# Weights of four stages of a transformer kernel loaded in earlier stages, and the products of the cross attention moved to one engine

## The diff under test

The weights become objects whose buffers are made ahead of the stage and whose loads are handed to an earlier stage: those of the projection of block 0, of the cross attention and of the projection of block 1 to the first stage (19 loads), those of the first local layer, with its tables and constants, to the second attention, one for each of its last ten heads. The waits of the four stages for them go. In the cross attention the fourth product goes to VectorE in both places, GpSimd keeps only the small deviations of the norm, and at the first tile TensorE runs its four weight products before it waits for the bias rows. The normalized x of block 1 gets a buffer of its own.

```diff
 def load_and_normalize(..., later):
             sp.dma_start(scale2[:].rearrange("p a d -> p (a d)"), w["ln12"].broadcast_to([P, 4 * D])).then_inc(s["kept"], 16)
+            for dst, src in later:
+                sp.dma_start(dst, src).then_inc(s["kept"], 16)
             sp.wait_ge(s["table"], 1)
...
-            sp.wait_ge(s["kept"], 5 * 16)
+            sp.wait_ge(s["kept"], (5 + len(later)) * 16)
...
+class LocalWeights:
...
+    def loads(self):
+        w = self.w
+        return [(self.wqkv[:, 0, u], w["Wqkv"][0, :, u]) for u in range(NG)] + \
+            [(self.scales[:, 0].rearrange("p j c -> p (j c)"), w["scales"][0].broadcast_to([P, 4 * WD])),
+             (self.rot0[:], w["rot"]), (self.masks[:], w["wmask"]), (self.identb[:], w["identb"]),
+             (self.shift[:], w["shift"]), (self.last[:], w["last"])]
...
 def windowed_layers(nc, XF, ident, w, held):
         def attention_there(eng, l):
-            eng.wait_ge(weights[l % 2], 2 * 16 * (l // 2 + 1))
+            if l:
+                eng.wait_ge(weights[l % 2], 2 * 16 * ((l + 1) // 2))
...
         def _(sp):
-            load_attention(sp, 0)
-            for dst, name in ((rot0[:], "rot"), (masks[:], "wmask"), (identb[:], "identb"), (shift[:], "shift"),
-                              (last[:], "last")):
-                sp.dma_start(dst, w[name]).then_inc(s["loaded"], 16)
             load_ffn(sp, 0)
             load_attention(sp, 1)
             load_ffn(sp, 1)
...
-            pe.wait_ge(s["loaded"], 5 * 16)
...
 def project_heads(...):
         def _(sp):
-            for dst, name in ((wq, "wq"), (wk, "wk"), (wkv, "wkv"), (bq, "bq"), (bk, "bk")):
-                sp.dma_start(dst[:], w[pre + name]).then_inc(s["weights"], 16)
...
-            pe.wait_ge(s["weights"], NWT)
...
 def attend_all(..., later):
+                if h >= H - len(later):
+                    sp.dma_start(*later[h - H + len(later)]).then_inc(s["later"], 16)
+            sp.wait_ge(s["later"], 16 * len(later))
...
 def cross_attention(...):
-            sp.dma_start(biases[:, 0:3 * D], w["m_bin"].broadcast_to([P, 3 * D])).then_inc(s["weights"], 16)
...
-            pe.wait_ge(s["weights"], 80)
...
-                else:
+                for l in ls:
+                    pe.matmul(psQ[:, l, 0:3 * D], xT[:, j % 2, l], win[:], start=True, stop=False)
+                if j == 0:
                     pe.wait_ge(s["brows"], 3)
                 for l in ls:
-                    pe.matmul(psQ[:, l, 0:3 * D], xT[:, j % 2, l], win[:], start=True, stop=False)
                     mm = pe.matmul(psQ[:, l, 0:3 * D], ones[:], brows[:, 0:3 * D], start=False, stop=True)
...
             for j in range(TB):
-                pool.wait_ge(s["qkv"], j + 1)
-                if j:
-
-                    pool.wait_ge(s["o"], j)
-                pool.tensor_tensor(prod[:, POOLED], qkv[:, j % 2, POOLED:L, 0:D].broadcast_to([P, L, D]),
-                                   qkv[:, j % 2, :, D:2 * D], ALU.mult).then_inc(s["pool_prod"], 1)
-                if j:
-                    deviations(j - 1)
-                pool.wait_ge(s["pn"], j + 1)
-                pool.tensor_tensor(heads(prod[:, POOLED]), weights_of_values(POOLED), heads(qkv[:, j % 2, :, 2 * D:3 * D]),
-                                   ALU.mult).then_inc(s["pool_pv"], 1)
-            deviations(TB - 1)
+                deviations(j)
...
-                for l in range(POOLED):
+                for l in range(L):
                     d = dve.tensor_tensor(prod[:, l], qkv[:, b, l:l + 1, 0:D].broadcast_to([P, L, D]),
                                           qkv[:, b, :, D:2 * D], ALU.mult)
...
-                for l in range(POOLED):
+                for l in range(L):
                     d = dve.tensor_tensor(heads(prod[:, l]), weights_of_values(l), heads(qkv[:, b, :, 2 * D:3 * D]), ALU.mult)
```

More of the change, by code:

```diff
@@ L79, in tokens, with __init__, loads, load_and_normalize @@
     return ap.rearrange("b (t p) f -> p (b t) f", p=P)
-def load_and_normalize(nc, w, V, X, XN, ident, side, scale1, scale2, bias, joined, joined_b):
+class Weights:
+    def __init__(self, tile, w, pre, gather):
+        KV = 2 * D if gather else D
+        shapes = dict(wq=[P, D], wk=[P, D], wkv=[P, KV], bq=[P, 1], bk=[P, 1], bkv=[P, KV])
+        if gather:
+            shapes.update(ws=[P, H], bs=[P, H])
+        self.tiles = {name: tile(pre + "_" + name, shape) for name, shape in shapes.items()}
+        self.sources = {name: w[pre + name] for name in shapes}
+        self.sources["bkv"] = w[pre + "bkv"].broadcast_to([P, KV])
+        if gather:
+            self.sources["bs"] = w[pre + "bs"].rearrange("h a -> a h").broadcast_to([P, H])
+    def loads(self):
+        return [(self.tiles[name][:], self.sources[name]) for name in self.tiles]
+class CrossWeights:
+    def __init__(self, tile, w):
+        self.win, self.wout, self.biases = tile("m_win", [P, 3 * D]), tile("m_wout", [P, D]), tile("m_biases", [P, 4 * D])
+        self.upto = tile("m_upto", [P, P], BF16)
+        self.w = w
+    def loads(self):
+        w = self.w
+        return [(self.biases[:, 0:3 * D], w["m_bin"].broadcast_to([P, 3 * D])),
+                (self.biases[:, 3 * D:4 * D], w["m_bout"].broadcast_to([P, D])),
+                (self.win[:], w["m_win"]), (self.wout[:], w["m_wout"]), (self.upto[:], w["upto"])]
+def load_and_normalize(nc, w, V, X, XN, ident, side, scale1, scale2, bias, joined, joined_b, later):
     FK, R, HID = FF // P, 2 * N, 32
@@ L263, in _, with __init__, loads, windowed_layers @@
             dve.tensor_tensor(X[:], X[:], Y[:, 0:WT], ALU.add)
-def windowed_layers(nc, XF, ident, w):
+class LocalWeights:
+    def __init__(self, tile, w):
+        self.wqkv, self.scales = tile("w_wqkv", [P, 2, NG, 3 * GW]), tile("w_scales", [P, 2, 2, 2 * WD])
+        self.rot0 = tile("w_rot0", [P, WT, 2, 2 * WD])
+        self.masks, self.identb = tile("w_masks", [P, 2, P], BF16), tile("w_identb", [P, P], BF16)
+        self.shift, self.last = tile("w_shift", [P, P]), tile("w_last", [P, P])
+        self.w = w
+    def loads(self):
+        w = self.w
+        return [(self.wqkv[:, 0, u], w["Wqkv"][0, :, u]) for u in range(NG)] + \
+            [(self.scales[:, 0].rearrange("p j c -> p (j c)"), w["scales"][0].broadcast_to([P, 4 * WD])),
+             (self.rot0[:], w["rot"]), (self.masks[:], w["wmask"]), (self.identb[:], w["identb"]),
+             (self.shift[:], w["shift"]), (self.last[:], w["last"])]
+def windowed_layers(nc, XF, ident, w, held):
     tiles = DEPTH * WT
@@ L281, in windowed_layers @@
         m = Memory(nc, ctx, "w_")
-        wqkv = m.sb("wqkv", [P, 2, NG, 3 * GW])
+        wqkv, scales, rot0, masks, identb = held.wqkv, held.scales, held.rot0, held.masks, held.identb
+        shift, last = held.shift, held.last
         wo = m.sb("wo", [P, 2, INNER // P, D])
@@ L289, in windowed_layers @@
         ln = m.sb("ln", [P, 2, 2])
-        scales = m.sb("scales", [P, 2, 2, 2 * WD])
-        rot0 = m.sb("rot0", [P, WT, 2, 2 * WD])
         rot = m.sb("rot", [P, 2, WT, 2, 2, WD])
[L293 to L296, removed]
         half = m.sb("half", [P, 1])
@@ L325, in windowed_layers @@
         pprT = psO[:, 0, P:3 * P].rearrange("p (c r) -> p c r", c=2)
-        names = """loaded const weights0 weights1 ffn0 ffn1 tables x_ps xsT_sb qk_full v_full squares v_sb rotated norms
+        names = """const weights0 weights1 ffn0 ffn1 tables x_ps xsT_sb qk_full v_full squares v_sb rotated norms
             clamped logs guess gg xgg corr rinv qk_added qk_rot qkT qkT_sb scores maxes probs zs rz scaled prT_ps prT_sb pv
@@ L654, in _ @@
             dve.memset(half[:], -0.5).then_inc(s["const"], 1)
-            dve.wait_ge(s["loaded"], 5 * 16)
             def tables(l):
@@ L918, in load_paired_rows, with project_heads @@
         sp.dma_start(kst[at:at + KINDS * SP3], band_rows.broadcast_to([KINDS * SP3, H // 2, N])).then_inc(rows, 16)
-def project_heads(nc, XN, XQ, ident, w, pre, qk_parts, qst, kst, vpad, flip, gather=None):
+def project_heads(nc, XN, XQ, ident, weights, pre, qk_parts, qst, kst, vpad, flip, gather=None):
     apart = XQ is not XN
@@ L929, in project_heads @@
         m = Memory(nc, ctx, pre + "p_")
-        wq, wk, wkv = m.sb("wq", [P, D]), m.sb("wk", [P, D]), m.sb("wkv", [P, KV])
-        bq, bqs, bk, bkv = m.sb("bq", [P, 1]), m.sb("bqs", [P, 1]), m.sb("bk", [P, 1]), m.sb("bkv", [P, KV])
+        wq, wk, wkv, bq, bk, bkv = (weights.tiles[n] for n in ("wq", "wk", "wkv", "bq", "bk", "bkv"))
+        bqs = m.sb("bqs", [P, 1])
         xT = m.sb("xT", [P, NC_, CH])
@@ L940, in project_heads @@
             kparts, vparts, sc = gather
-            ws, bs = m.sb("ws", [P, H]), m.sb("bs", [P, H])
+            ws, bs = weights.tiles["ws"], weights.tiles["bs"]
             krest, vrest = m.sb("krest", [P, TB, D]), m.sb("vrest", [P, TB, D])
@@ L944, in project_heads @@
             vr = vrest[:].rearrange("p t (h d) -> p t h d", d=HD)
```

(52 more changed lines are left out.)

## The computation

```python
xn = layernorm(x)
x = x + L0_attn(xn) + L0_ffn(xn)        # block 0
xn = layernorm(x)
x = x + L1_attn(xn) + L1_ffn(xn)        # block 1

# L0_attn: q, k, v = heads(xn @ W + b), 16 heads of 8; softmax over a band of +-128, over 256 chosen
#          tokens (top_k of xn @ Ws + bs) and over the first 64; the mean of the three @ Wo + bo

# L0_ffn begins with a cross attention over the FOUR SEQUENCES at one position:
qkv = xn @ in_proj_w.T + in_proj_b                      # L = 4 sequences, 4 heads of 32
scores = einsum('nhld,nhmd->nhlm', q, k) / sqrt(32)     # 4 x 4 scores per position and head
o = einsum('nhlm,nhmd->nhld', softmax(scores), v)
y1 = layernorm(xn + o @ out_proj_w.T + out_proj_b)
# then 8 experts with capacity, and a layernorm

# L1_attn: full attention, 16 heads of 8, with a bias table of relative positions
# L1_ffn: 6 layers of local attention (window 32, 16 heads of 64, rotary) and gated feed-forward
```

## The kernel as it stood

| quantity | value |
|---|---|
| median of 3 runs | 1444.27 us (1444.11 to 1522.4) |
| profiled execution, time and span | 1446.02 us, 1444.2 us |
| busy: PE, VectorE, ScalarE, GpSimd | 78%, 68%, 53%, 38% |
| mean granted clock of TensorE, slowest core | 0.869 |
| first stage: product of the experts' weights ends on PE | 47.6 us |
| projection of block 0: first weight issued | 51.19 us |
| cross attention: first weight issued, last search step near | 87.38 us, 256 us |
| projection of block 1: first weight issued | 572.14 us |
| local layers: VectorE idle from | 805.0 us |

### Its profile

How to read it: one execution, slowest core, us unless ns; L and a number is a source line. 1 busy time by engine, 2 the same in 40 slices (tenths; PEclk the granted TensorE clock), 3 DMA queues, 4 the chain that set the end, 5 groups by cost and what they waited for, 6 DMA issues and landing times. The chain is left out here.

```text
span 1444.2 us, 43269 instructions; the slowest of 8 cores (1427.6 to 1444.2 us)
## 1 busy us (share of the span) xinstructions
PE 1130.7 (78%) x16917; PEld 792.8 (55%) x16917; DVE 982.9 (68%) x2489; ACT 763.7 (53%) x1823; POOL 542.0 (38%) x907
## 2 busy tenths in 40 slices
PE   3616664759998670399999389999989999999985
PEld 1414543535665540156666146776767777767764
DVE  4148776766775076278887279786877878878851
ACT  1112222226666300167776057787876778878862
POOL 2122221011111102000000078786776778878850
PEclk9867677869999685679999589999999999999995
DMA  7133000000000000432120511212211122121100
GB/s 210 38 82 63 1 1 1 3 18 4 5 4 5 20 0 8 108 100 86 67 89 24 183 31 32 75 32 59 80 60 49 57 60 76 33 64 29 32 28 10
DMA packets 50773, 69.53 MB, mean 48 GB/s; under 512 B 12608, under 2 KB 42826, under 8 KB 49500
## 3 DMA queue, kind: packets, MB, share of 16 engines
q1 hardware_dynamic: 45004, 53.82, 13.2%
q10 hardware_dynamic: 5568, 12.95, 3.0%
HBM read 46.58 MB, written 4.13 MB: 35 GB/s over the span
## 5 line engine op out<-in xcount | busy, mean ns | idle before, releaser
L805 POOL TENSOR_TENSOR w_turned<-w_tc,w_tsn 128x512 f32<-128x512 f32 x120 | 152.7, 1272 | 22.2 <-DVE w_tsn L680 22.0
L416 PE MATMUL w_psQK<-w_wqkv,w_xsT 128*128 128x512 f32 x240 | 129.4, 622 | 9.8 <-DVE w_tsn L680 9.0
L1382 ACT ACTIVATE a_prT<-a_psE 128x512 f32<-128x512 f32 (+1 forms) x192 | 100.9, 578 | 63.8 <-PE a_psE L1225 62.6
L589 ACT ACTIVATE w_pr<-w_psS,w_nmax 128x64 f32<-128x64 f32 x480 | 111.7, 315 | 43.1 <-DVE w_nmax L695 41.3
L833 POOL TENSOR_TENSOR w_qk<-w_turned,w_rn 128x512 f32<-128x512 f32 x120 | 128.1, 1067 | 8.5 <-POOL w_rn L820 0.8
L1653 DVE CUSTOM_DVE_ANT_0 c_z<-c_ps,c_bt 128x1024 f32<-128x1024 f32 x80 | 97.1, 1215 | 13.1 <-DMA c_bt<-bias 12.9
L1627 ACT ACTIVATE c_pr<-c_z,c_nmax 128x1024 f32<-128x1024 f32 x80 | 91.3, 1141 | 24.8 <-DVE c_nmax L1653 24.6
L702 DVE TENSOR_REDUCE w_zs<-w_pr 128x4 f32<-128x256 f32 x120 | 49.2, 410 | 68.6 <-ACT w_pr L589 68.6
L557 ACT ACTIVATE w_sq<-w_psQK 128x512 f32<-128x512 f32 x120 | 72.1, 601 | 38.1 <-PE w_psQK L416 36.9
L1570 PEld LDWEIGHTS c_ps<-ident,c_pr 128*128 128x128 f32 x640 | 72.2, 146 | 35.8 <-issue 32.4
L1570 PE MATMUL c_ps<-ident,c_pr 128*128 128x128 f32 x640 | 91.8, 289 | 0.0
(11 more groups left out here) (350 smaller groups left out, 2978.9 us busy)
## 6 DMA issues: line engine op xcount, KB each, us to landing
c_bt<-bias SPq DMA_DIRECT2D x16, 768.0 KB
w_vs<-w_v SPq DMA_DIRECT2D x120, 96.0 KB, 2.1
w_wqkv<-Wqkv_dram ACTq DMA_DIRECT2D x4, 1536.0 KB
w_wqkv<-Wqkv_dram SPq DMA_DIRECT2D x2, 1536.0 KB
w_vs<-w_v SPq DMA_DIRECT2D x96, 32.0 KB, 1.9
V<-x_dram SPq DMA_DIRECT2D x4, 512.0 KB, 6.7
ln_w1T<-e_w1T_dram SPq DMA_DIRECT2D x1, 2048.0 KB
ln_w<-e_w_dram SPq DMA_DIRECT2D x1, 2048.0 KB
```

The costliest lines, as they stand in the source:

```text
L416: pe.matmul(psQK[:], xsT[:, WIN + t * P:WIN + (t + 1) * P], wqkv[:, b, u, 0:2 * GW], start=True, stop=True)\
L589: e = act.activation(pr[:, n % PR, c, keys], psS[:, c, keys], ACT.Exp, bias=nmax[:, n % 2, c, f:f + 1])
L805: pool.tensor_tensor(turned[:, n % 3], tc[:, n % 2].rearrange(flat), tsn[:, n % 2].rearrange(flat), ALU.add)\
L1382: act.activation(prT[:, j % 2, u, 0:width], psE[n % BANKS][:, 0:width], ACT.Exp).then_inc(s["probs"], 1)
```

## Expected

The prediction took the landing of the last weight, no engine's load, to bound the four openings. Its terms: 5.8 + 5.1 + 13.5 + 10.5 + 4.5 - 1.5 = 38 us, so 1444.3 - 38 = 1406 us; range 1397 to 1416.

## Measured

The kernel now needs 2.8% less time.

| quantity | before | after |
|---|---|---|
| median time | 1444.19 us | 1404.35 us (4 runs, 1402.25 to 1405.08) |
| ratio after/before, 95% interval | | 0.9716 [0.9691, 0.974] |
| profiled execution, time and span | 1446.02, 1444.2 us | 1405.08, 1403.2 us |
| mean granted clock, slowest core | 0.869 | 0.883 |

The kernel is 39.8 us faster.

What follows compares the result with a forecast made beforehand.

Steps and rivals of the forecast that it cites:

- Openings of the projections: Start of both projections: with the weights already there, about 5.8 us go in the first and 5.1 in the second.
- Opening of the local layers: First local layer: VectorE idle 14.46 us until the last load landed; about 13.5 us go.
- Opening of the cross attention: Cross attention's start: first evacuation of q, k and v at about 95 instead of 105.70; 10.5 us go.
- Products: Cross attention's eight tiles: VectorE takes over GpSimd's products, yet saves some 0.6 us per tile, 4.5 us in all.
- the 10.9 us that counting instructions gives: Cross attention: GpSimd's share moved to VectorE, eight times two instructions of 0.68 us, as added work.
- two engines that hinder each other: Cross attention: beside GpSimd's product, a VectorE product takes up to 1762 ns for 677, the shift 1004 for 161.
- The forecast's own balance per tile: Cross attention, VectorE: four products in 2.55 us where three took 2.96; behind the softmax 0.63 paid, 0.84 regained.
- The charge of 1.5 us: First stage and second attention: 1.5 us lost to the loads that now sit there.
- the five terms: Gains forecast for two projections, first local layer, cross attention's opening and its products: 5.8, 5.1, 13.5, 10.5, 4.5 us.

## Afterwards

### Why the prediction was right, and where a term was off

The main cause of the 39.8 us is that four stages no longer open with idle engines behind their weights. Put back alone, the loads of the first local layer cost 14.7 us (1419.01 us against 1404.35) and the 19 loads of the two projections and the cross attention 18.7 us (1423.02). Together that is about 33 of the 39.8 us. Two smaller parts are read from the traces, as they are too small for the times of whole executions: 3.3 us for the products of the cross attention, which VectorE now does alone (its loop of 8 tiles takes 131.5 us with GpSimd's share given back to it and nothing else changed, and 128.2 without), and 2.8 us for TensorE's new order at the first tile of the cross attention.

- **Openings of the projections: 5.8 and 5.1 us forecast from the gap between the first load and the first instruction behind the last.** The medians over the cores give 6.5 and 5.5. The core that was read, core 5, got only 4.0 in the first projection, and the reason is TensorE's clock, told below.
- **Opening of the local layers: 13.5 us forecast.** 13.3 measured, and 13.6 came back when the loads were put back. In this stretch of the kernel before, no engine worked and the 16 DMA engines were the limit (core 5, busy time by stretch; columns: PE, PE load, VectorE, ScalarE, GpSimd, granted clock, DMA share, GB/s):

```profile
805.70:819.40 13.70, 0.00 (x0) 0.00 (x0) 0.00 (x0) 0.00 (x0) 0.00 (x1) 0.50 0.91 241
```

- **Opening of the cross attention: 10.5 us forecast, as loads and new order in one.** 10.7 measured. With the loads back and the new order kept, the stretch grew by 6.7 us; with the loads early and the old order, by 2.8. The two sum to 9.5; the other 1.2 us is not resolved, since the stretch ran from 15.8 to 21.8 us on single cores before the change.
- **Products: 4.5 us forecast, against the 10.9 us that counting instructions gives.** The loop over the tiles shrank by 4.2 us, and giving GpSimd its products back cost 3.3 us of loop. The mechanism, two engines that hinder each other, was right; it is visible instruction by instruction in the kernel before (timeline of one tile, VectorE and GpSimd):

```profile
155.97 0.69 DVE L1985 TENSOR_TENSOR m_prod<-m_qkv 128x512 f32<-128x512 f32 x1
...
156.57 1.76 DVE L1985 TENSOR_TENSOR m_prod<-m_qkv 128x512 f32<-128x512 f32 x1
...
158.25 0.68 DVE L1985 TENSOR_TENSOR m_prod<-m_qkv 128x512 f32<-128x512 f32 x1
...
156.00 1.79 POOL L1905 TENSOR_TENSOR m_prod<-m_qkv 128x512 f32<-128x512 f32 x1 [4.12 <-DVE m_o L2026]
```

VectorE's first product runs at its own speed; its second is held until GpSimd's ends at 157.79, and takes 1.76 us in place of 0.68; the third is free again. GpSimd's own 1.79 us is about 0.7 us longer than its other product, 1.05 us: it seems to have waited for VectorE's first. With both of GpSimd's products run as spare work whose results nobody uses, VectorE was stretched in the same way and the kernel took 1418.03 us, 13.7 more. The Trainium skill, SBUF — State Buffer, section SBUF: two separate sides, describes this as an exclusive lock on a pair of ports that VectorE and GpSimd share, held for a whole instruction, and counts VectorE instructions with two inputs in SBUF, beside a GpSimd instruction that reads SBUF, among those that take it. By that rule the trace agrees: one instruction is stretched and its neighbours aren't, where a shared bandwidth would slow them all.
- **The size of that term.** That 4.2 us lies so near to the 4.5 forecast is partly luck. The forecast's own balance per tile, 0.41 us saved in the first group of products, 0.63 paid and 0.84 got back behind the softmax, is 0.62 us, which is 5.0 over eight tiles and not 4.5. At equal waits the freed VectorE does gain about 5 us; 2 of them were given back, since VectorE now waits 19.3 us for the evacuated outputs where it waits 17.4 with the products split over both engines. TensorE makes these outputs, and its products for them took 31.1 us over the first seven tiles where they took 29.2. The forecast left TensorE's part of the tile where it was. The remaining 0.9 us of the 4.2 is the difference between the kernel before (132.4 us) and the changed kernel with its products split (131.5), where VectorE does the same work: in the kernel before some cores had the lower clock in the loop. Its cores 4 and 5, then core 5 with the products split and core 5 of the changed kernel (columns as above; the windows run from the first product to the last sum):

```profile
100.50:231.90 131.40, 74.06 (x524) 53.89 (x524) 108.11 (x269) 34.02 (x65) 31.31 (x30) 0.79 0.10 20
107.20:241.50 134.30, 80.29 (x524) 57.55 (x524) 108.12 (x270) 34.09 (x64) 31.31 (x30) 0.73 0.11 18
...
87.80:219.30 131.50, 74.09 (x524) 54.29 (x524) 108.01 (x270) 33.97 (x64) 31.31 (x30) 0.79 0.14 23
...
89.90:218.10 128.20, 78.18 (x524) 56.47 (x524) 102.38 (x285) 34.41 (x64) 8.87 (x14) 0.76 0.14 23
```

Why the granted clock is lower in the changed kernel's loop than with the products split stays open.
- **The charge of 1.5 us for the loads in their new places.** This step is not borne out: nothing in the first stage answers to it. The stage took 49.0 us without the 19 loads and 48.1 with them, with cores scattering by 4 us. The second attention took 204.6 us before and 205.0 after; with the ten loads taken out of the changed kernel alone it took 202.5, so a cost of up to 2 us there stays possible and unshown.

The forecast of 1406 us stood 1.7 us above the measured 1404.35. Its terms without the charge sum to 39.4 us, against 39.8 measured, so the charge is nearly the whole of the difference. A difference of this size is within the scatter of single executions (1402.3 to 1405.1 us after the change), so it says little by itself; the five terms, at most 0.7 us off each in the medians over the cores, say more.

### What to carry to other kernels

Where stages open behind a barrier, look for the first instruction of each stage that a DMA released. Here the gap in front of it went nearly in full once the loads were in an earlier stage whose queue and DMA engines had room, and its size could be read in advance. Before giving a product to GpSimd to relieve VectorE, compare the shortest and the longest duration of the same VectorE instruction: if the longest ones stand beside GpSimd's work, what VectorE loses there can exceed what it hands over. And read a stage from all cores; one core's granted clock hid a third of a gain here.

### What had not been expected

TensorE's half clock outlasts the idle gap that goes before it. Around the opening of the first projection, core 5, first before and then after the change (busy time by stretch, columns as above):

```profile
57.00:63.00 6.00, 5.09 (x11) 2.63 (x12) 0.00 (x0) 1.64 (x4) 0.00 (x0) 0.50 0.00 0
```

```profile
50.00:59.00 9.00, 8.76 (x21) 5.87 (x22) 0.69 (x1) 1.57 (x3) 4.41 (x4) 0.50 0.00 0
```

The idle gap shrank from 9.6 to 3.7 us, and yet the clock fell to half (1.2 of 2.4 GHz) in both. Before, part of the slow stretch lay over the idle gap and 6 us of it over work; after, 9 us of it lay over work. So core 5 gained 4.0 us in the projection (36.2 to 32.2), while the seven others needed 29.4 to 30.2 us after the change.

On core 5 the loads that opened the local layers moved 241 GB/s at a DMA share of 0.91 in the kernel before, and 264 GB/s at a share of 0.85 when they were put back, while the other cores opened the same stage. No run here has fewer cores loading, so whether the cores slow each other is not shown.
